# Second pass of a layer norm and attention stage: normalisation on ScalarE, output bias on GpSimd, other order on VectorE

**Trace summary.** One profiled execution on the slowest core, in us unless ns is written; L12 is line 12 of the kernel. 1 busy time (PEld: TensorE's weight loads), 2 busy tenths in 40 slices (PEclk: granted clock), 3 DMA queues, 4 the chain that ended last, 5 costly groups with the idle time before them and its releaser, 6 DMA issues.

```text
span 808.4 us, 13501 instructions
## 1 busy us (share of the span) xinstructions
PE 637.5 (79%) x3836; PEld 544.0 (67%) x3837; DVE 438.0 (54%) x1088; ACT 330.6 (41%) x758; POOL 357.8 (44%) x384
## 2 busy tenths in 40 slices
PE   3882789798888799869997998469899888988900
PEld 3881678676767678758885897358777676777700
DVE  6329754435353546267773886835445353543546
ACT  4874243424242435346662443314434243433400
POOL 1564646565656574403330100055565655655510
PEclk9999999999999999989999998599999999999955
DMA  9664123222222231244433442022222222222179
GB/s 331 210 203 105 36 80 121 67 79 69 84 68 82 69 90 58 81 137 156 154 108 108 128 143 79 2 70 67 69 80 72 87 72 84 65 77 78 60 254 369
DMA packets 52015, 87.98 MB, mean 109 GB/s; under 512 B 15634, under 2 KB 31425, under 8 KB 51468
## 3 DMA queue, kind: packets, MB, share of 16 engines
q1 hardware_dynamic: 21334, 43.69, 16.2%
q0 software_dynamic: 13664, 35.42, 14.0%
q10 hardware_dynamic: 16982, 8.43, 3.6%
HBM read 53.96 MB, written 35.39 MB: 111 GB/s over the span
## 4 chain that ended last, share of the span: by engine, by line
PE 55%; another core or an unknown queue 14%; DVE 11%; DMA 8%; ACT 5%; issue 5%; SPq 1%; POOL 1%; ACTq 0%; DVEq 0%; POOLq 0%
PE ps L847 13%; PE ps L845 11%; PE ps L846 11%; PE ps L836 9%; DMA work<-y_dram 4%; PE ps L1044 3%; PE ps L863 3%; PE ps L840 2%; PE ps L903 2%; ACT aT_hi L687 1%; DVE xs L1427 1%; DVE aT_lo L1371 1%; DMA xn_dram<-work 1%; DVE work L1326 1%
## 5 line engine op out<-in xcount | busy, mean ns | idle before, releaser
L500 POOL DMA_INDIRECT y_dram<-work,sidx x142 | 143.2, 1009 | 155.9 <-ACT work L704 119.7
L836 PE MATMUL ps<-cst,work 128*128 128x128 f32 x816 | 134.2, 291 | 53.1 <-DVE aT_lo L1371 26.8
L492 POOL DMA_INDIRECT work<-xn_dram,gidx x142 | 139.9, 985 | 50.1 <-issue 40.8
L836 PEld LDWEIGHTS ps<-cst,work 128*128 128x128 f32 x816 | 103.7, 152 | 73.6 <-issue 54.4
L845 PE MATMUL ps<-up_hi,xT_hi 128*128 x284 | 120.1, 423 | 13.2 <-issue 6.8
L1379 DVE TENSOR_SCALAR work<-ps 128x256 f32<-128x256 f32 x142 | 57.1, 418 | 124.5 <-issue 83.4
L847 PE MATMUL ps<-up_hi,xT_lo 128*128 x284 | 113.7, 400 | 6.1 <-issue 5.8
L846 PE MATMUL ps<-up_lo,xT_hi 128*128 x284 | 113.2, 399 | 3.7 <-issue 3.4
L694 ACT ACTIVATE work<-ps 128x256 f32<-128x256 f32 x142 | 51.9, 392 | 149.7 <-PE ps L847 105.5
L845 PE MATMUL ps<-dn_hi,aT_hi 128*128 x284 | 95.7, 337 | 0.0
L704 ACT ACTIVATE work<-ps,slot_gate 128x256 f32<-128x256 f32 x142 | 59.7, 472 | 75.7 <-PE ps L847 46.0
(11 more groups left out here) (146 smaller groups left out, 1148.6 us busy)
## 6 DMA issues: line engine op xcount, KB each, us to landing
work<-y_dram SPq DMA_DIRECT2D x32, 512.0 KB, 5.3
xs<-L_attn_x SPq DMA_DIRECT2D x4, 1024.0 KB, 10.0
work<-L_ffn_gate_up_proj SPq DMA_DIRECT2D x8, 512.0 KB
q_dram<-work ACTq DMA_DIRECT2D x16, 256.0 KB, 2.2
work<-q_dram SPq DMA_DIRECT2D x16, 256.0 KB, 2.7
out<-xs SPq DMA_DIRECT2D x16, 256.0 KB, 5.9
xn_dram<-work SPq DMA_DIRECT2D x16, 255.0 KB, 3.9
xn_dram<-work ACTq DMA_DIRECT2D x16, 255.0 KB, 2.2
```

Source lines behind the costliest of these rows:

```text
L492: pool.indirect_dma_start(xg[:, k, u, 1:H + 1], None, xn_dram[n], bass.IndirectOffsetOnAxis(ap=gidx[:, 2 * s + u:2 * s + u + 1], axis=0)). ...
L500: pool.indirect_dma_start(y_dram[n], bass.IndirectOffsetOnAxis(ap=sidx[:, 2 * s + u:2 * s + u + 1], axis=0), ysb[:, k, u, :], None, bounds ...
L836: ins = nc.tensor.transpose(ps[:, bank, k:k + P], src[:, u, c * P:(c + 1) * P], ident)
```

**Starting point.**

- median of 3 runs: 805.74 us (805.32 to 814.22)
- profiled execution: 810.15 us, span 808.4 us
- TensorE busy: 637.5 us (79%)
- VectorE busy: 438.0 us (54%)
- ScalarE busy: 330.6 us (41%)
- GpSimd busy: 357.8 us (44%)
- share of TensorE in the chain that ended last: 55%

**Reference program.**

```python
x = x + 0.5 * ffn(layernorm(x), Wr, Wup, bup, Wdn, bdn)    # 8 experts, top 2, gelu-like gate
x = x + attn(layernorm(x), Wq, bq, Wk, bk, Wv, bv, Wo, bo)
x = x + 0.5 * ffn(layernorm(x), Wr, Wup, bup, Wdn, bdn)

def attn(x):                       # 16 heads of 16, no softmax
    q, k, v = x @ Wq + bq, x @ Wk + bk, x @ Wv + bv
    q, k = rope(q), rope(k)
    score = einsum('blhd,bmhd->bhlm', q, k) / sqrt(16)
    ctx = einsum('bhlm,bmhd->blhd', score, v)
    return ctx @ Wo + bo
```

**Modification.** In the first pass GpSimd adds `bo`, broadcast to all partitions, to x of each group once that group is normalised. The bias matmuls of `attend` and the rows of `bo` in the bias tile are gone. In the second pass ScalarE normalises, with scale and shift that VectorE computes with one more small instruction; VectorE does this after it has added the next group. TensorE turns (transposes) the unit matrix 10 times before the last group's transposes and 6 times before the last logits.

```diff
@@ SyncE, before the first pass
             sp.wait_ge(qk_lo, 1)
+            sp.dma_start(out_bias[:, :], bo.rearrange("(a o) -> a o", a=1).to_broadcast([P, H])).then_inc(out_bias_in, 16)
             load_folded(wv, Wv, bv, out_w_loaded)
@@ GpSimd
+            def add_out_bias(g):
+
+                pool.wait_ge(A.xn, g + 1)
+                nc.gpsimd.tensor_tensor(pair(xs, g), pair(xs, g), out_bias[:, None, :].to_broadcast([P, 2, H]),
+                                        ALU.add).then_inc(x_biased, 1)
+
             def first_pass(g, j, it):
                 if isinstance(g, int) and g >= NG - 2:
+                    add_out_bias(g)
                     return
...
                 nc.gpsimd.tensor_tensor(i, i, roti, ALU.add).then_inc(rot_done, 1)
-
+                add_out_bias(g)
+
+            pool.wait_ge(out_bias_in, 16)
             stages(pool, first_pass)
@@ ScalarE
             for q in (0, Q32, Q64):
                 act.dma_start(bstage[q:q + E, :], bdn).then_inc(bias_loaded, 16)
-                act.dma_start(bstage[q + E:q + E + 1, :], bo.rearrange("(a o) -> a o", a=1)).then_inc(bias_loaded, 16)
...
             def second_pass(g, j, it):
                 b = j % 2
                 static = isinstance(g, int)
+                wait(act, L[1].xn_stored[b], 16 * (it * 2 + j // 2))
+                normalise(L[1], xn_r[:, b], g, b)
                 if not (static and g + 3 >= NG):
                     q_high(g + 3, 1 - b)
                 norm_step(L[1], 1, g, b, first=static and g == 0)
@@ TensorE
                     if u == 0:
                         wait(pe, x_done, g - 1)
-                    bias(o, E)
-                    if u == 0:
                         pe.wait_ge(q_lo, g + 1)
                     for a in range(KC):
                         ins = product(o, xT[0][:, b, u, a, :], xT[1][:, b, u, a, :], qk_w[0][:, a, 0:H],
-                                      qk_w[1][:, a, 0:H], a == KC - 1)
+                                      qk_w[1][:, a, 0:H], a == KC - 1, start=a == 0)
...
                     logits(l, g - 1, 1 - b)
+                if static and g == NG - 2:
+                    pe.wait_ge(x_done, NG - 1)
+                    keep_running(10)
             stages(pe, second_pass)
+            keep_running(6)
             logits(l, NG - 1, 1)
@@ VectorE
-                dve.wait_ge(bias_loaded, 16 * 6)
+                dve.wait_ge(bias_loaded, 16 * 3)
...
-            def normalise(l, dst, g, b, inverted):
-
-                st.need(inverted)
-                for u in range(2):
-                    ins = v.tensor_scalar(dst[:, u, 0:H], xs[:, bass.ds(g * 2 + u, 1), :].rearrange("p a h -> p (a h)"),
-                                          mv[b][u][:, 0:1], small[:, 12 + 2 * b + u:13 + 2 * b + u],
-                                          ALU.subtract, ALU.mult)
-                ins.then_inc(l.xn, 1)
-
...
             def second_pass(g, j, it):
                 b, static = j % 2, isinstance(g, int)
-                k = it * 2 + j // 2
-                inverted = inverse(l1, g, b)
                 if not (static and g + 1 >= NG):
                     add_out(g + 1, 1 - b)
-                wait(dve, l1.xn_stored[b], 16 * k)
-                normalise(l1, xn_r[:, b], g, b, inverted)
+                scale_and_shift(l1, g, b)
                 if not (static and g + 1 >= NG):
                     dve.wait_ge(x_done, g + 2)
                     moments(l1, g + 1, 1 - b)
                 if not (static and g + 3 >= NG):
                     q_low(g + 3, 1 - b)
 
+            dve.wait_ge(x_biased, NG)
             add_out(0, 0)
```

More of the change, by code:

```diff
@@ L175, in build @@
         biases = sb("biases", [P, NB], BF16)
+        out_bias = sb("out_bias", [P, H], F32)
         select = sb("select", [P, E + 1, P], BF16)
@@ L269, in build @@
         out_w_loaded = sem("out_w_loaded")
+        out_bias_in, x_biased = sem("out_bias_in"), sem("x_biased")
         raw_loaded = [sem(f"raw_loaded{b}") for b in range(2)]
```

**Effect.** Change in run time: +0.61%.

| | before | after |
|---|---|---|
| median of 37 runs each | 811.88 us | 816.12 us |
| span of the profiled execution | 808.4 us | 813.6 us |
| VectorE busy | 438.0 us | 438.7 us |
| ScalarE busy | 330.6 us | 344.1 us |
| GpSimd busy | 357.8 us | 376.6 us |

The ratio after to before is 1.0061, 95% interval 1.0040 to 1.0082: slower by some 5 us, and within 2%. The ratio is one of means without the slow executions, so it is not quite the quotient of the two medians. Single executions of either kernel scatter by about 1%, so single times carry little here, and the stages in the traces carry the argument. Each kernel has one trace. The tail does not, as the granted clock falls in it at different moments. The median of before is now of 37 runs, not of 3.

What follows compares the result with a forecast made beforehand. The prediction took TensorE to bound the second pass, then a ScalarE-VectorE loop of 3.2 us per group. Gains of 2.2 us (groups), 0.2 us (first product) and 0.5 us (end) took 805.7 to 803.0 us, range 799.5 to 806.5.

Steps and rivals of the forecast that it cites:

- TensorE sets the pace, and the bias matmuls cost it 0.12 to 0.17 us each: Second pass: TensorE bounds each group at 3.36 us; without two bias matmuls, TensorE alone would take 3.05 to 3.1 us.
- the 0.2 us at the first product: Second pass, first product: 0.2 us gained because its bias is gone.
- A loop over two engines appears, 3.19 us, and 13 groups gain 0.17 us each: Second pass: ScalarE-VectorE loop, taken as 3.2 us per group; some 13 TensorE-bound groups gain 0.17 us each, 2.2 us.
- the loop as forecast: Second pass: normalise, q copy, subtraction, add, reciprocal to shift, shift and handover over ScalarE and VectorE, 3.19 us per group.
- At the end 0.5 us gained: End of second pass: normalisation 0.25, shift 0.2, perhaps 0.5 us idle transposes, against up to 1.5 us faster logits.
- The last logits run faster by up to 1.5 us: End of second pass, where the clock falls to 0.80: last logits and what follows run up to 1.5 us faster.
- the prediction's fillers: Idle transposes at the end: perhaps 0.5 us ahead of the last group; in return last logits up to 1.5 us faster.
- GpSimd's add fits beside the first pass: First pass: GpSimd's bias add, about 1.4 us, fits into its 3.1 us idle time per group; TensorE is busy throughout.
- The three DMA issues give nothing: Kernel start: three DMA issues taken from ScalarE lie beside full DMA queues, so they gain nothing.
- The strongest way to the other side: Second pass: two-engine loop takes 3.6 us per group, handovers costing 0.1 us more each; pass 3.5 us longer, kernel 809 us.

**Why the prediction was wrong.**

Predicted were 803 us, 2.9 us less than before, with a range up to 806.5; measured were 816.12 against 811.88 us, ratio 1.0061 (1.0040 to 1.0082). The direction was missed. Of the 13.1 us between forecast and measurement, 6.1 are the base: the forecast started from a median of 3 runs, 805.74 us. Below, the second pass is measured from the first add of the attention's output to x to the last copy of router logits; its body ends, and its tail begins, with the last such add. Fillers are the 16 transposes of the unit matrix.

**The main cause: the normalisation on ScalarE.** Without the fillers the changed kernel differs from the one with the bias move alone only in who normalises and in VectorE's order: its second pass took 58.68 us instead of 52.60, 6.1 us more, 3.4 in the body and 2.7 in the tail. The whole kernels say the same: medians of 825.77 and 819.76 us on one chip, ratios to the kernel before of 1.0071 (1.0031 to 1.0111) and 0.9970 (0.9937 to 1.0003). In all the stage grew from 54.72 to 60.77 us: the bias move took 2.1 us off, the normalisation on ScalarE put 6.1 us on, and the fillers another 2.1 us, in an execution whose clock had fallen before they began. Each kernel has one trace. The body repeated to 0.02 us in four kernels that share it; the parts in the tail depend on when the clock fell.

**"TensorE sets the pace, and the bias matmuls cost it 0.12 to 0.17 us each": right in kind, too small.** With the bias move alone the group went from 3.36 to 2.95 us, so at least 0.20 us per bias matmul, 3.0 us over the body, against TensorE's 3.05 to 3.1 us per group forecast. Of the 0.2 us at the first product 0.11 came: from the subtraction that ends the middle to the first add 2.49 us passed instead of 2.60.

**"A loop over two engines appears, 3.19 us, and 13 groups gain 0.17 us each": the loop was found, but mis-sized by 0.18 us, and the groups were miscounted.** The loop was named in the right order: normalise, copy q, subtract, add, shift. It took 3.37 us per group on average. From the shift's start to the start of the normalisation 0.35 us passed, not 0.21; to the q copy 1.00, not 0.98; the subtraction took 0.61 to 0.75 us to the next add, not 0.57. A forecast of 2.2 us from a difference of 0.17 us per group hung on handovers that no row of the kernel before showed for this pair of instructions. Nor were there 13 groups to gain: in the kernel before the first five distances between adds were 2.54 to 2.99 us, below even the loop as forecast. They grew from 14.33 to 15.46 us, and the other ten shrank from 32.89 to 32.14. The body became 47.60 us, before 47.22.

**"At the end 0.5 us gained": the step that failed most.** The tail grew from 7.50 to 13.17 us, 5.7 of the 6.05 us that the stage lost. The prediction counted durations (0.25 us for the normalisation, 0.2 for the shift), and left out that ScalarE does its work in program order. The last shift was ready at 499.44 us, and the normalisation started at 501.58, right behind a copy of logits for which ScalarE had waited on TensorE; before, VectorE had no such copy in its way. The group before the last had to wait 1 us in the same way, and TensorE idled 1.38 us for it.

What this order costs is read where the clock was at 1.00 in both of two variants of the changed kernel. From the transposes of the group before the last to those of the last, 2.82 us passed with the normalisation behind the copies (a variant that copies the transposed q ahead of the normalisation in every group; called the q-copy variant below) and 1.84 us with the last normalisation ahead of them (and no fillers): 1.0 us. Without fillers, moving the normalisation cut the tail from 11.07 to 9.24 us, but 0.85 us of this are clock. At full clock the changed order would put the last transposes 5.85 us behind the last add, where before it was 3.82: 2.0 us later (an estimate, 3.03 and 2.82 us added).

**"The last logits run faster by up to 1.5 us": they did not, and more work fell to half clock.** In the profiled execution the clock fell within that idle time. TensorE's four transposes took 1.12 us instead of 0.66, and the logits of each of the last three groups 1.72 us, where one set takes 0.96 us at full clock and the last two together had taken 3.15 us; the granted clock read 0.67 in 498 to 500 us (0.97 before) and 0.50 from 500. The fillers, forecast at 0.5 us ahead of the last group, came when it was already down, took 2.38 and 1.52 us, and the tail was 2.1 us longer than without them.

The program alone did not set that moment. With only the last normalisation moved ahead the instructions up to there are the same and TensorE waited 1.37 us, but the transposes took 0.66 us at full clock. In the q-copy variant, whose tail has the same order, the same fillers and again a wait of 1.37 us, the clock stayed at 1.00 throughout and the tail took 8.49 us. By that run about 4.3 us of the tail's 13.17 hang on the clock (an estimate), and how often it falls so early was not measured. In the kernel before with the fillers alone the clock was at 1.00 to the end as well, and the tail 0.7 us shorter. So the prediction's fillers can do what it expected of them, and in the profiled execution they did the reverse.

**"GpSimd's add fits beside the first pass": right. "The three DMA issues give nothing": not shown.** GpSimd's add took 1.29 us per group (1.4 forecast), and the first pass kept its step: the transposes that stand at 420.18 us before stand at 420.08 us after. No run took the DMA issues away alone, and the start of the second pass cannot tell: over the eight traces its first add lies between 443.45 and 455.46 us.

**The strongest way to the other side** was a loop of 3.6 us that makes the second pass 3.5 us longer. The handovers did cost more, but the loop came to 3.37 us and the body grew by 0.4 us; in the trace the rest of the loss sat in the tail. What stays open: the whole kernel without fillers, with a stage of 58.7 us, was not measurably faster than with them (1.0071 and 1.0061), as single executions scatter by 1%; how the tail of a usual execution divides between order and clock, as one was traced of each kernel; and what part each of TensorE's short waits has in the fall of the clock.

**What to carry to other kernels.**

When work moves to an engine with time to spare, write down the new loop over all engines and every wait that the engine's program order puts ahead of the moved work, at the end of the stage too: there an operation that only feeds a later group stands in front of the last one's chain. An engine that is idle half of the time can still be the wrong place. A gain of 5% per group that rests on handovers between engines is not safe until these handovers are read for just that pair, and it holds only for the groups that the old limit held. Fillers lengthened the chain where the clock had fallen before they began (11.07 to 13.17 us), and went with a shorter one where it was still up (7.50 to 6.82 us). And a stage whose clock may fall at different moments needs more than one trace.

**What the runs showed of the hardware.**

A tiny VectorE instruction can be held until a GpSimd add ends. In the first pass of the changed kernel the shift of 128x2 elements, both inputs in SBUF, took 0.94 us and ended 0.02 us behind GpSimd's add; over 370 to 425 us its mean was 906 ns where it was 160 ns before:

```profile
396.66 1.31 POOL L527 TENSOR_TENSOR xs<-xs,out_bias 128x512 f32 x1
396.86 0.15 DVE L1195 RECIPROCAL small<-small 128x2 f32<-128x2 f32 x1
...
397.05 0.94 DVE L1201 SCALAR_TENSOR_TENSOR small<-sbmv,small 128x2 f32<-128x2 f32 x1
```

The reciprocal ahead of it, with one input, kept its 0.15 us in the same add. The Trainium skill, "GPSIMD Engine Reference", section "Specifications", says that GpSimd shares its SBUF interfaces with VectorE, with contention for VectorE instructions that have two SBUF inputs; the trace agrees for this one, 0.94 against 0.16 us. It cost the kernel nothing here, as VectorE had waited 0.68 us on average for ScalarE in each group of the first pass before (7.5 us over 370 to 425 us, 0.6 us after), and TensorE was busy throughout in both.

The same 16 transposes of a constant met TensorE's clock in different states. In the kernel before with them added, TensorE had been busy for 1.8 of the 2 us before they began, and the clock stayed at 1.00. In the changed kernel it had idled 1.38 us, the clock fell from 1.00 to 0.50 within that time, and it stayed at 0.50 through transposes and logits. But such a wait does not decide it: in the variant that copies the transposed q ahead of the normalisation TensorE idled 1.37 us in the same place, and the clock read 1.00 to the end of the tail. Among the traces of the changed kernel and its variants, the clock first fell 2.9, 3.3, 4.3 and 4.5 us behind the last add, and in the fifth not before the tail was over.
